# A graph and mixture-of-experts kernel: edge loads in even parts, a 16-bit inverse permutation, a shorter last half group, and part of a sum on GpSimd

**Profile.** How to read it: one execution, slowest core, us unless ns; L and a number is a source line. 1 busy time by engine, 2 the same in 40 slices (tenths; PEclk the granted TensorE clock), 3 DMA queues, 4 the chain that set the end, 5 groups by cost and what they waited for, 6 DMA issues and landing times.

```text
span 2837.8 us, 49332 instructions
## 1 busy us (share of the span) xinstructions
PE 2249.9 (79%) x13381; PEld 1597.5 (56%) x13382; DVE 1768.6 (62%) x4113; ACT 1372.7 (48%) x2816; POOL 1396.3 (49%) x1533
## 2 busy tenths in 40 slices
PE   0299977767767458997688876888888699999998
PEld 0044434434334348896466655666666577777776
DVE  3978988888888776424499995666666621222211
ACT  0186657666666221222666644555555343333433
POOL 1377747777776403653388885777777300000000
PEclk9999989999999757998755557888888799999999
DMA  2071004443333414665421142333333300000000
GB/s 68 15 285 72 1 21 135 122 124 97 99 100 96 61 47 130 200 212 154 120 47 47 47 134 72 107 107 106 106 107 107 49 1 9 0 9 9 0 9 8
DMA packets 122566, 229.98 MB, mean 81 GB/s; under 512 B 30154, under 2 KB 73728, under 8 KB 119168
## 3 DMA queue, kind: packets, MB, share of 16 engines
q0 software_dynamic: 52160, 125.40, 16.7%
q1 hardware_dynamic: 70336, 103.78, 11.4%
HBM read 184.71 MB, written 44.37 MB: 81 GB/s over the span
## 4 chain that ended last, share of the span: by engine, by line
PE 35%; POOL 22%; DVE 21%; issue 14%; DVEq 4%; DMA 2%; ACT 1%; SPq 1%; ACTq 0%; POOLq 0%
POOL arena L618 13%; PE banks L949 13%; PE banks L977 6%; DVE work L1616 6%; POOL arena L664 5%; DVE X L1737 4%; PE banks L903 4%; PE banks L894 3%; PE banks L789 3%; DVE work L1724 2%; DVE work L1615 2%; PE banks L805 2%; POOL arena L674 1%; DVEq L1710 1%; PE banks L855 1%
## 5 line engine op out<-in xcount | busy, mean ns | idle before, releaser
L618 POOL DMA_INDIRECT work<-relation_table,idx x416 | 396.5, 953 | 179.8 <-issue 121.4
L805 PE MATMUL banks<-work 128*128 128x416 f16 x1704 | 359.4, 356 | 145.7 <-DVE work L1616 140.7
L618 POOL DMA_INDIRECT arena<-gat_table,idx x416 | 394.3, 948 | 148.7 <-issue 126.3
L1234 ACT ACTIVATE work<-iota_tile,early 128x416 f16<-128x416 f16 x386 | 243.8, 632 | 235.0 <-PE banks L805 232.6
L1320 ACT ACTIVATE arena<-banks,bn_t,bn_s 128x320 f32<-128x320 f32 x320 | 196.4, 617 | 311.8 <-PE banks L949 311.5
L805 PEld LDWEIGHTS banks<-work 128*128 128x128 f16 x1704 | 134.4, 100 | 362.5 <-DVE work L1616 207.8
L1616 DVE SCALAR_TENSOR_TENSOR work<-banks,early 128x256 f16<-128x256 f32 (+1 forms) x576 | 314.6, 599 | 0.9 <-PE banks L805 0.9
L1098 PE MATMUL banks<-arena 128*128 128x260 f32 x832 | 294.7, 496 | 25.0 <-DVE work L2172 17.7
L2048 DVE SCALAR_TENSOR_TENSOR X<-banks,wf,X 128x256 f32 (+1 forms) x200 | 88.9, 480 | 350.0 <-PE banks L977 350.0
L630 POOL DMA_INDIRECT sorted_edges<-early x208 | 209.8, 1009 | 165.5 <-DVE early L1586 101.0
L2093 DVE TENSOR_REDUCE work<-banks 128x1024 f32 (+1 forms) x208 | 247.3, 1217 | 15.7 <-PE banks L1058 14.4
(11 more groups left out here) (332 smaller groups left out, 3845.0 us busy)
## 6 DMA issues: line engine op xcount, KB each, us to landing
arena<-in_L_ffn_W_dram SPq DMA_DIRECT2D x66, 512.0 KB, 3.7
relation_table<-work SPq DMA_DIRECT2D x25, 1024.0 KB, 3.9
work<-column_rows SPq DMA_DIRECT2D x104, 128.0 KB, 3.1
work<-relation_table,idx POOLq DMA_INDIRECT x416, 2.8
arena<-gat_table,idx POOLq DMA_INDIRECT x416
work<-routed_outputs SPq DMA_DIRECT2D x50, 128.0 KB, 2.7
arena<-in_L_ffn_W_dram SPq DMA_DIRECT2D x16, 256.0 KB, 6.5
sorted_edges<-early POOLq DMA_INDIRECT x208
```

The costliest lines, as they stand in the source:

```text
L618: pool.indirect_dma_start(dest[c][u], None, table, bass.IndirectOffsetOnAxis(ap=idx[:, at:at + 1], axis=0)).then_inc(arrived[c], 16)
L805: mm = pe.matmul(bank[at + f][:, 0:T], slot_oh[u][:, f * P:(f + 1) * P], tile_oh[u], start=(first and u == 0), stop=(last and u == 3))
L1234: step.done(act.activation(away[u - 1], iota_tile[:, :], ACT.Abs, scale=-1.0, bias=tiles[:, ds(j * 4 + u, 1)]))
```

**Starting point.**

| | before |
|---|---|
| median of three runs | 2834.62 us |
| profiled execution | 2839.62 us |
| its span in the profile | 2837.8 us |
| busy PE / DVE / ACT / POOL | 2249.9 / 1768.6 / 1372.7 / 1396.3 us |
| mean of one L664 (GpSimd one-hot), 104 of them | 1568 ns |
| chain of waits: POOL L618, PE L949, POOL L664, POOL L674 | 13.3%, 12.6%, 5.0%, 1.4% |

**Reference program.**

```python
# x (3125, 256) f32; src, dst, edge_type_8 (50000,) int32, dst sorted; edge_weight (50000,) f32
x = x + rgcn(layernorm(x), w_rgcn, src, dst, edge_type_8, edge_weight)   # 8 relations, block-diagonal weights
x = x + top2_moe(layernorm(x)*gamma + beta)    # 8 experts, 256 -> 512 (gelu) -> 256, two experts per node
x = x + gat(layernorm(x), (row=src, col=dst))  # 4 heads of 64
x = x + dense_moe(layernorm(x))                # all 8 experts, three layers of 256, batch norm and relu
# gat:
e = leaky_relu(hl[row] + hr[col], 0.2)
e_max = segment_max(e, row); ee = exp(e - e_max[row])
out = segment_sum(ee / segment_sum(ee, row)[row] * h[col], row)
```

**Patch.** The edge loads of 127 rows are issued as 112 rows and 15 rows. The two one-hots of the inverse permutation and the node numbers become f16 (the numbers lowered by 1600, to fit), with the two choices of a node in two accumulations. The last group of the dense experts stands outside TensorE's loop and its second half has 245 columns (the nodes that exist), on TensorE and ScalarE. GpSimd, after its mask, adds the last six of the 13 values onto the first six; VectorE's sum then takes seven.

```diff
+            even = lastp // 16 * 16
             for k, a in enumerate((dst, src, rel, wgt.bitcast(I32))):
-                sp.dma_start(ints[k][0:lastp, :], a[0:lastp * EC].rearrange("(p c) -> p c", c=EC)).then_inc(edges_in, 16)
+                for p0, p1 in ((0, even), (even, lastp)):
+                    sp.dma_start(ints[k][p0:p1, :], a[p0 * EC:p1 * EC].rearrange("(p c) -> p c", c=EC)
+                                 ).then_inc(edges_in, 16)
...
-        inv_toh = wk(5120, 2 * NT * TE).rearrange("p (c t) -> p c t", t=TE)
-        inv_soh = [wk(8192 + a * P, P) for a in range(4)]
+        inv_bank = [bank[7][:, k * 64:k * 64 + TE] for k in range(2)]
+        inv_toh = wk(5120, NT * TE).bitcast(F16).rearrange("p (c t) -> p c t", t=TE)
+        inv_soh = [wk(8192 + a * P, P // 2).bitcast(F16) for a in range(4)]
...
-                pe.matmul(bank[7][:, 0:TE], inv_soh[c % 4], inv_toh[:, c, :], start=(c == 0),
-                          stop=(c == 2 * NT - 1)).then_inc(inv_mm, 1)
+                pe.matmul(inv_bank[c // NT], inv_soh[c % 4], inv_toh[:, c, :], start=(c % NT == 0),
+                          stop=(c % NT == NT - 1)).then_inc(inv_mm, 1)
...
-                dve.tensor_scalar(inv_soh[c % 4], iota_p[:, :], inv_slot[:, c // NT, c % NT:c % NT + 1],
-                                  inv_id[:, c // NT, c % NT:c % NT + 1], ALU.is_equal, ALU.mult).then_inc(inv_oh, 1)
+                dve.tensor_scalar(inv_soh[c % 4], iota_slot[:, :], inv_slot[:, c // NT, c % NT:c % NT + 1],
+                                  inv_id[:, c % NT:c % NT + 1], ALU.is_equal, ALU.mult).then_inc(inv_oh, 1)
...
-                pool.tensor_tensor(out, looked, hot, ALU.mult).then_inc(pick_ok, 1)
+                step.done(pool.tensor_tensor(out, looked, hot, ALU.mult))
+                step.settle()
+                n3 = picked[b % 2].rearrange("p (n a) -> p n a", a=AH)
+                pool.tensor_tensor(n3[:, :, 0:AH // 2], n3[:, :, 0:AH // 2], n3[:, :, AH // 2 + 1:AH], ALU.add
+                                   ).then_inc(pick_ok, 1)
...
-                                  picked[b % 2].rearrange("p (n a) -> p n a", a=AH), AX, ALU.add).then_inc(hre_ok, 1)
+                                  picked[b % 2].rearrange("p (n a) -> p n a", a=AH)[:, :, 0:AH // 2 + 1], AX, ALU.add
+                                  ).then_inc(hre_ok, 1)
...
-                with pe.Fori(0, NG) as g:
-                    group(g)
+                with pe.Fori(0, NG - 1) as g:
+                    group(g, (HG, HG))
+                group(NG - 1, (HG, N - (NG - 1) * GC - HG))
```

More of the change, by code:

```diff
@@ L284, in program @@
         inv_slot, inv_tile = [wk(10480 + a * 2 * NT, 2 * NT).rearrange("p (k t) -> p k t", k=2) for a in (2, 3)]
-        inv_id = wk(10480 + 8 * NT, 2 * NT).rearrange("p (k t) -> p k t", k=2)
+        inv_id = wk(10480 + 8 * NT, NT)
+        inv_late = wk(10480 + 9 * NT, NT)
         inv_v, inv_w, inv_empty, inv_own = [wk(10480 + 10 * NT + a * TE, TE) for a in range(4)]
-        inv_toh = wk(5120, 2 * NT * TE).rearrange("p (c t) -> p c t", t=TE)
-        inv_soh = [wk(8192 + a * P, P) for a in range(4)]
+        MID = NT * P // 2
+        assert MID <= 2048
+        inv_bank = [bank[7][:, k * 64:k * 64 + TE] for k in range(2)]
+        inv_toh = wk(5120, NT * TE).bitcast(F16).rearrange("p (c t) -> p c t", t=TE)
+        inv_soh = [wk(8192 + a * P, P // 2).bitcast(F16) for a in range(4)]
         xt = [wk(4096 + b * D, D) for b in range(XR)]
@@ L934, in experts, with group @@
                 yslot = [bank[4 + t // 2][:, (t % 2) * D:(t % 2 + 1) * D] for t in range(GT)]
-                def group(g):
+                def group(g, cols):
                     gg = g + NG
@@ L948, in hidden @@
                             for k in range(n):
-                                mm = pe.matmul(bank[2 * (r % 2) + j][:, 0:HG], weights[k], source(k, j),
+                                mm = pe.matmul(bank[2 * (r % 2) + j][:, 0:cols[j]], weights[k], source(k, j),
                                                start=(k == 0), stop=(k == n - 1))
@@ L953, in x_in_cols @@
                     def x_in_cols(k, j):
-                        return xnT[:, k * GC + j * HG:k * GC + (j + 1) * HG]
+                        return xnT[:, k * GC + j * HG:k * GC + j * HG + cols[j]]
                     def first(e):
@@ L963, in second @@
                             hidden(e, 2 + c, [W1_sb[1][:, e, k, c * P:(c + 1) * P] for k in range(KD)],
-                                   lambda k, j: hid[:, e % 2, k, j * HG:(j + 1) * HG])
+                                   lambda k, j: hid[:, e % 2, k, j * HG:j * HG + cols[j]])
                     def outs(e):
@@ L1310, in group @@
                     turned_rows(g + NG, 0)
+                    cols = (HG, N - (NG - 1) * GC - HG) if last else (HG, HG)
                     for e in range(NX):
@@ L1316, in group @@
                                 act.wait_ge(hid_mm, g * hn + (2 * r + j + 1))
-                                o = hid[:, e % 2, c, j * HG:(j + 1) * HG]
-                                i_ = bank[2 * (r % 2) + j][:, 0:HG]
+                                o = hid[:, e % 2, c, j * HG:j * HG + cols[j]]
+                                i_ = bank[2 * (r % 2) + j][:, 0:cols[j]]
                                 q = 2 * e + c % 2
@@ L1687, in _ @@
             step.settle()
-            dve.wait_ge(edges_in, 16 * 8)
+            dve.wait_ge(edges_in, 16 * 12)
             keys(0)
@@ L1860, in _ @@
             step.done(dve.tensor_scalar(inv_i[1], place_x[:, :, :], 7, None, ALU.logical_shift_right))
-            step.done(dve.tensor_scalar(inv_id[:, 0, :], iota_b[:, :], float(P), node_id[:, 0:1], ALU.mult, ALU.add))
+            step.done(dve.tensor_scalar(inv_id, iota_b[:, :], float(P), node_id[:, 0:1], ALU.mult, ALU.add))
             step.done(dve.tensor_scalar(inv_own, iota_tile[:, 0:TE], float(P), node_id[:, 0:1], ALU.mult, ALU.add))
@@ L1865, in _ @@
             step.done(dve.tensor_copy(inv_tile, inv_i[1]))
-            step.done(dve.tensor_scalar(inv_id[:, 1, :], inv_id[:, 0, :], float(NT * P + 1), None, ALU.add))
-            step.done(dve.tensor_scalar(inv_id[:, 0, :], inv_id[:, 0, :], 1.0, None, ALU.add))
+            step.done(dve.tensor_scalar(inv_late, inv_id, float(MID), None, ALU.is_ge))
             step.settle()
+            step.done(dve.scalar_tensor_tensor(out=inv_id, in0=inv_id, scalar=-float(MID), in1=inv_late,
+                                               op0=ALU.add, op1=ALU.add))
             step.done(dve.tensor_tensor(inv_toh, iota_tile[:, 0:TE].unsqueeze(1).to_broadcast([P, 2 * NT, TE]),
@@ L1875, in _ @@
                     dve.wait_ge(inv_mm, c - 3)
-                dve.tensor_scalar(inv_soh[c % 4], iota_p[:, :], inv_slot[:, c // NT, c % NT:c % NT + 1],
-                                  inv_id[:, c // NT, c % NT:c % NT + 1], ALU.is_equal, ALU.mult).then_inc(inv_oh, 1)
+                dve.tensor_scalar(inv_soh[c % 4], iota_slot[:, :], inv_slot[:, c // NT, c % NT:c % NT + 1],
+                                  inv_id[:, c % NT:c % NT + 1], ALU.is_equal, ALU.mult).then_inc(inv_oh, 1)
             dve.wait_ge(inv_mm, 2 * NT)
-            step.done(dve.tensor_scalar(inv_v, bank[7][:, 0:TE], -1.0, None, ALU.add))
+            step.done(dve.tensor_copy(inv_w, inv_bank[0]))
@@ L1880, in _ @@
             step.settle()
-            step.done(dve.tensor_scalar(inv_w, inv_v, float(NT * P), -float(NT * P), ALU.is_ge, ALU.mult))
-            step.done(dve.tensor_scalar(inv_empty, inv_v, 0.0, None, ALU.is_lt))
+            step.done(dve.tensor_tensor(inv_v, inv_bank[1], inv_w, ALU.add))
             step.settle()
-            step.done(dve.tensor_tensor(inv_w, inv_w, inv_v, ALU.add))
-            step.done(dve.scalar_tensor_tensor(out=inv_empty, in0=inv_own, scalar=float(2 * NT * P + 1), in1=inv_empty,
-                                               op0=ALU.add, op1=ALU.mult))
+            step.done(dve.tensor_scalar(inv_w, inv_v, 0.0, -1.0, ALU.is_gt, ALU.mult))
@@ L1887, in _ @@
+            step.done(dve.tensor_scalar(inv_empty, inv_v, 0.0, None, ALU.is_equal))
             step.settle()
-            dve.tensor_scalar(idx_x[:, :], inv_w, 0.0, None, ALU.max).then_inc(inv_ok, 1)
-            dve.tensor_tensor(idx_y[:, :], inv_empty, inv_v, ALU.add).then_inc(inv_ok, 1)
+            step.done(dve.scalar_tensor_tensor(out=inv_v, in0=inv_v, scalar=float(MID), in1=inv_w,
+                                               op0=ALU.add, op1=ALU.add))
+            step.done(dve.scalar_tensor_tensor(out=inv_empty, in0=inv_own, scalar=float(2 * NT * P - MID),
+                                               in1=inv_empty, op0=ALU.add, op1=ALU.mult))
@@ L1890, in _ @@
+            step.settle()
+            dve.tensor_copy(idx_x[:, :], inv_v).then_inc(inv_ok, 1)
+            step.done(dve.tensor_scalar(inv_w, inv_bank[1], 0.0, float(NT * P), ALU.not_equal, ALU.mult))
+            step.done(dve.tensor_tensor(inv_empty, inv_empty, inv_v, ALU.add))
```

(2 more changed lines are left out.)

**After the run.** Change in run time: -0.67%.

The changed kernel takes 2815.62 us, the median of four runs (2815.42 to 2817.71), against 2834.19 us for the kernel before, measured beside it: a ratio of 0.9933 (95% interval 0.9921 to 0.9946), 18.6 us less. The profiled execution has a span of 2813.6 us; the one before, at 2837.8 us, was one of the longer runs of its kernel, so the spans differ by 24.2 us and the times by 18.6 us. The times decide; the traces show where it went.

The account below looks back on a forecast made before the run. Four places run one after another, bound by edge loads, TensorE in the inverse, nearly full GpSimd and VectorE in the pick stage, and the last group's matmuls; -25 - 10 + 20 - 4 = -19, so 2816 us, range 2798 to 2834.

Parts of the forecast that it names:

- Start: Loads of the edge lists: spread over all DMA engines they end near 21 us, the sort starts earlier, minus 25 us.
- a multiple of 16: Edge-list loads: a row count of this kind should spread over all DMA engines, unlike the 127-row loads 7.8 us apart.
- Inverse: Inverse permutation: 50 f16 passes replace 100 f32 ones, the one-hot ring sets about 0.22 us each, minus 10 us.
- Pick stage: Pick stage: GpSimd's load of 11.8 us lengthens 24 rounds of 11.21 us by 0.6 us; with ScalarE's wait, plus 20 us.
- the wait for ScalarE: Pick stage, GpSimd: part of its 1.15 us wait stays, included in the plus 20 us.
- Last group: Last group of the dense experts: 64 matmuls lose 75 columns, 0.063 us each, minus 4 us.
- The total: Whole kernel: the four effects add to -19, so 2816 us, range 2798 to 2834; chance of faster 0.82.

**Why the total came out as forecast, and some of its terms did not.**

The main cause of the 18.6 us is the loading of the four edge lists, whose 127 full rows now come as 112 and 15. With this part of the change alone the kernel took 2806.18 us, 28.7 us less than before. Before, VectorE waited idle until 46.41 us for four lists that came in at 25 GB/s; now it starts at 17.07 us, and all that follows starts earlier by as much. A second cause works against it: in the pick stage, where the attention layer looks up a value for each edge, GpSimd's add of the last six of the 13 numbers costs 29.6 us (2815.62 us with it, 2786.04 us with the pick stage as it was). The 16-bit inverse (about 10 us) and the narrower last half group (7.9 us) make up the rest: -28.7 - 10 + 29.6 - 7.9 = -17.0 us, against -18.6 us measured.

**Start: forecast -25 us, measured -28.7 us.** The forecast said that 127 rows are not spread over all DMA engines and that the wait for them is passed on in full. The runs bear out both. The size was a little short: the landing was set near 21 us, from twelve issues of 0.47 us and some microseconds of landing, but the issues were done at 15.43 us and VectorE began 1.64 us later. It also put the four full loads 7.8 us apart; their issues began 2.7, 7.9 and 7.9 us apart. The reason given, a multiple of 16, was too narrow: with the loads cut at 126 rows and 1 row VectorE started at 17.27 us and the kernel took 2814.73 us, the same. The Trainium skill, page "DMA: Bandwidth & Descriptors", section "Why a DMA increments its semaphore by 16 and not by 1", says that a load runs on the largest number of engines, up to 16, that divides the slowest dimension of both its sides, here the rows, and that 127 get one. By that rule 112 rows get 16 and 126 rows get 14. The traces agree as far as they go: from 14 to 21 us, under a load of 127 rows, the 16 DMA engines were busy for 7% of the time, about one engine's worth; from 12 to 17 us it was 62% with 112 and 15 rows and 70% with 126 and 1. That it is 14 engines in one case and 16 in the other no run shows.

**Inverse: forecast -10 us, measured about -10 us.** This is the product that finds the node of each place of the routed experts. From the first one-hot to the first index written the old kernel took 22.99 us (1061.42 to 1084.41) and the new one 12.77 us (1029.81 to 1042.58). A step is 0.22 us (11.24 us for 50), as forecast. VectorE's three more short operations are in the 12.77 us or behind it; to the first gather the gain is 9.8 us, in these two traces and again in two other kernels that agree up to this point (1049.89 us with the old inverse, 1040.11 us with the new one).

**Pick stage: forecast +20 us, measured +29.6 us. This is the step that failed in size.** The forecast laid GpSimd's operations end to end, 11.8 us in a round of four groups that lasted 11.2 us. GpSimd's own share of a round is that much: 11.79 us of 12.32 us in the changed kernel. With the same add done aside, on numbers that nobody waits for, it is 11.81 us of 11.96 us, GpSimd was busy for 94% of the time (168.70 of 180 us), and the kernel took 20.2 us more than without the add. The forecast was 20 us too, but not made up in this way. It had 24 rounds of 0.6 us, 14 us, and the other 6 us, a quarter of a microsecond a round, for the wait for ScalarE that stays. With the add aside that wait was 0.15 us, and a part that the forecast did not have made up for it: in the first three of the 26 rounds VectorE has no maxima to reduce, a round without the add took 10.0 us on average, and the add cost 1.8 us in each, 5.4 us in all.

The term that was too small is the wait for ScalarE. In the changed kernel it was 0.53 us a round. What was not counted is the place of the add. It stands between the mask and VectorE's sum, so the numbers come later (the add is 0.39 us, with 0.07 us before it), and the chain of waits of the changed kernel runs once in each round from that add through a reduction of VectorE, the matmuls of TensorE and the copy of ScalarE back to GpSimd's next mask. With the add on this loop the round is 12.32 us, beside it 11.96 us, and without it 11.29 us. The 0.36 us between the first two, in 23 rounds, are 8.3 us of the remaining 9.4 us. The gain of the shorter sum is already taken off in them; how large it is in this kernel was not measured.

**What the add was to relieve was not the limit.** VectorE was 92% busy in the stage and looked like the full engine. With its sum shortened from 13 numbers to 7 and no add at all on GpSimd, the kernel took 2783.9 us against 2786.04 us, and the stage 282.0 us instead of 285.3 us: some 2 to 5 us could be had, by whichever of these one goes. In the round without the add GpSimd waited 1.33 us for ScalarE's copies; what holds those up was not tested. The price was 0.39 us on GpSimd and 0.07 us of waiting for its own result, for 0.1 us on VectorE in each group. The Trainium skill, page "GPSIMD Engine Reference", section "Elementwise — side-by-side cycle accounting", gives an f32 add of 2048 elements as 1.96 times slower on GpSimd. The exchange here was worse, 0.39 us on GpSimd for 0.1 us on VectorE (its sum went from 0.36 to 0.27 us); it is not the same comparison, since the operation is short and VectorE had to make its pass over the rest in any case.

**Last group: forecast -4 us, measured -7.9 us.** The forecast took 0.27 us as the time of a matmul and counted 64 matmuls. It is the time of one record, and an f32 matmul has two: 128 records lose 0.063 us each, which is 8 us. The chain of waits shows 7.61 us for the 32 records of an expert where it showed 8.61 us, and there are eight experts. With both halves wide again, outside the loop, the kernel took 2823.56 us and each expert 8.61 us; from the start of the last group to the end the traces have 119.4 us with wide columns and 111.2 us with narrow ones.

**The total: forecast 2816 us, measured 2815.62 us.** It fits because the errors cancel: 3.7 us too little gain at the start and 3.9 us at the end, 9.6 us too little loss in the pick stage. The inverse came out as forecast. The parts add up to 17.0 of the 18.6 us; single runs of one kernel lie some microseconds apart, and the rest is not more than that. The same holds for the lead that the two traces show beyond the parts (41.5 us at the first gather of the routed experts, 45.1 us at the pick stage): a kernel with the new edge loads alone also gained 37.5 us up to the pick stage in its trace and 28.7 us in its time.

**What to carry to other kernels.**

Before work is moved to an engine with room, add up both engines for one round of the loop: 4 x 0.46 us put onto one whose own work filled 10.0 us of 11.3 us is more than fits, whatever it spares the other. Then look where the moved work stands: on the way of a value that others wait for it costs more than beside it (29.6 us against 20.2 us here). And a load that moves 25 GB/s while a neighbour moves 340 GB/s is worth a look at its number of rows; cutting 127 rows into 112 and 15, or 126 and 1, gave 29 us.

**What the runs showed of the hardware.**

- The number of rows can set the rate of a load: with 127 rows of 1568 bytes a list took about 8 us at 25 GB/s, and the issues on the queue were held up with it (7.54 to 7.81 us for each of the last three full lists), while 112 and 15 rows, or 126 and 1, were all in 6.2 to 6.4 us after the first issue, for all four lists.
- An f32 matmul is two records in the profile and an f16 matmul one: the 50 products of the inverse had 100 records of 58 columns in f32 (21.59 us) and 50 in f16 (11.15 us). A count of matmuls from the source and a time from the rows have to be brought together first.
- Short two-input operations on GpSimd are not in proportion to their elements: 0.32 us for 64 columns, 0.39 us for 96 and 0.57 us for 208, so a small add is mostly its fixed part (an estimate from the last two: 1.6 ns a column, and 0.24 us without any).
